# Gate stage of an expert block: weight halves made in eight pieces of 1024 columns instead of two of 4096

### What does this kernel compute?

```python
gate = jax.nn.softmax(x @ Wg + bg, axis=-1)
thr = jax.nn.sigmoid(x @ Wt + bt) * MAX_THRESHOLD
adapted = gate - thr
mask = (adapted >= 0).astype(x.dtype)
w = adapted * mask
s = jnp.sum(w, axis=-1, keepdims=True)
s = jnp.where(s == 0, jnp.ones_like(s), s)
w = w / s
h = jax.nn.gelu(jnp.einsum('td,edf->etf', x, W1) + b1[:, None, :])
eo = jnp.einsum('etf,efd->etd', h, W2) + b2[:, None, :]
out = jnp.einsum('te,etd->td', w, eo)
```

### What does the change do?

The list of weight pieces that the gate stage splits has eight entries of 1024 columns (two experts each) in place of two of 4096. The number of columns, the engines and the order of the program on each engine stay: VectorE makes eight copies before its first addition, and each copy's semaphore lets one subtraction of GpSimd go.

```diff
@@ -2275,9 +2275,11 @@
                         sp.dma_start(b2[:, :], d["b2"]).then_inc(moe_loaded, 16)
                         sp.wait_ge(gate_loaded, 16)
                 layernorm(nc, "ln2_", x, h, center, mean, eps_col[:, :], mod0[:, 4, :], mod0[:, 3, :])
-                moe_gate(nc, "mg_", h, gw[:, 0:9], gw[:, 9:18], ident, w_dram,
-                         [tuple(a[:, :, :].rearrange("q a b -> q (a b)") for a in (w1_full, *w1)),
-                          tuple(a[:, :, :, :].rearrange("q a b c -> q (a b c)") for a in (w2_full, *w2))], moe_loaded, 48)
+                eighths = [tuple(a[:, 2 * n:2 * n + 2, :].rearrange("q a b -> q (a b)") for a in (w1_full, *w1))
+                           for n in range(4)]
+                eighths += [tuple(a[:, 2 * n:2 * n + 2, :, :].rearrange("q a b c -> q (a b c)") for a in (w2_full, *w2))
+                            for n in range(4)]
+                moe_gate(nc, "mg_", h, gw[:, 0:9], gw[:, 9:18], ident, w_dram, eighths, moe_loaded, 48)
             moe(nc, "mo_", x, h, w1, gw[:, 18:50], w2, b2[:, :], w_dram, mod0)
 
         with PhaseMemory(nc, "c_") as c:
```

### Where does the old version spend its time?

How to read it: one execution, slowest core, us unless ns; L and a number is a source line. 1 busy time by engine, 2 the same in 40 slices (tenths; PEclk the granted TensorE clock), 3 DMA queues, 4 the chain that set the end, 5 groups by cost and what they waited for, 6 DMA issues and landing times. The chain is left out here.

```text
span 2231.8 us, 41735 instructions
## 1 busy us (share of the span) xinstructions
PE 1975.7 (89%) x14076; PEld 1242.2 (56%) x14076; DVE 1712.9 (77%) x4337; ACT 1296.4 (58%) x2668; POOL 960.9 (43%) x879
## 2 busy tenths in 40 slices
PE   6968988976999999759999987999998889999976
PEld 3323333335777777337777754666664556666544
DVE  3659999956888888558888847878775977877766
ACT  4954444444666666424444435777776557777765
POOL 0359999922000000353444433545443545544435
PEclk9979999987999999888999988999999999999998
DMA  1023323212111110192202111011010011101000
GB/s 66 3 80 121 105 104 122 76 76 79 39 39 58 57 39 1 74 278 50 58 25 52 27 52 50 18 25 32 18 36 31 0 30 31 24 21 37 19 6 33
DMA packets 44530, 116.71 MB, mean 52 GB/s; under 512 B 5416, under 2 KB 14400, under 8 KB 41856
## 3 DMA queue, kind: packets, MB, share of 16 engines
q1 hardware_dynamic: 44320, 114.06, 16.8%
HBM read 82.71 MB, written 16.12 MB: 44 GB/s over the span
## 5 line engine op out<-in xcount | busy, mean ns | idle before, releaser
L552 DVE TENSOR_TENSOR_SCAN ms_st<-ms_ring,ms_inp 128x1024 f32<-128x1024 f32 x128 | 286.1, 2278 | 3.3 <-ACT ms_ring L508 1.1
L593 PE MATMUL ms_p_y<-ms_st,k_consts 128*128 128x512 f32 x512 | 251.2, 614 | 33.1 <-DVE ms_st L552 32.6
L1741 ACT ACTIVATE at_pr<-at_ms,at_nb,at_rnq 128x128 f32<-128x128 f32 x512 | 246.8, 486 | 3.4 <-DVE at_nb L1840 3.3
L830 ACT ACTIVATE mo_hid<-mo_p_up,b_gw 128x512 f32<-128x512 f32 x256 | 169.7, 693 | 131.5 <-PE mo_p_up L94 130.8
L1798 DVE SCALAR_TENSOR_TENSOR at_turned<-at_p_unit,d_dv,d_tables 128x512 f32<-128x512 f32 x240 | 169.7, 745 | 91.5 <-PE at_p_unit L94 90.9
L508 ACT ACTIVATE ms_ring<-a_delta 128x1024 f32<-128x1024 f32 x128 | 131.7, 1029 | 169.8 <-DVE ms_st L552 169.8
L1311 ACT ACTIVATE ba_pT<-ba_p_t 128x512 f32<-128x512 f32 x240 | 133.3, 596 | 161.9 <-PE ba_p_t L1195 160.0
L1162 POOL TENSOR_SCALAR_AFFINE_SELECT ba_pT<-ba_pT 128x512 f32<-128x512 f32 x224 | 138.8, 637 | 168.6 <-ACT ba_pT L1311 167.4
L593 PEld LDWEIGHTS ms_p_y<-ms_st,k_consts 128*128 128x128 f32 x512 | 88.3, 189 | 194.0 <-DVE ms_st L552 124.0
L87 DVE TENSOR_TENSOR mo_hid_lo<-mo_hid,mo_hid_hi 128x512 fp32r<-128x512 f32 x256 | 173.5, 691 | 15.1 <-ACT mo_hid_hi L834 9.7
L1913 POOL TENSOR_TENSOR at_pr<-at_pr,at_rs 128x256 f32<-128x256 f32 x256 | 167.1, 672 | 32.4 <-DVE at_rs L1848 32.2
(11 more groups left out here) (271 smaller groups left out, 5211.4 us busy)
## 6 DMA issues: line engine op xcount, KB each, us to landing
a_h<-B_scratch SPq DMA_DIRECT2D x32, 512.0 KB
ms_B_rest<-B_scratch SPq DMA_DIRECT2D x32, 512.0 KB, 4.4
mo_wb<-w_scratch SPq DMA_DIRECT2D x8, 2048.0 KB
at_v_mid<-at_v SPq DMA_DIRECT2D x24, 512.0 KB, 4.4
qk_scratch<-c_hi SPq DMA_DIRECT2D x32, 256.0 KB, 4.8
c_kst<-qk_scratch SPq DMA_DIRECT2D x16, 416.0 KB
c_qx<-qk_scratch SPq DMA_DIRECT2D x64, 104.0 KB
bw_w_full<-in_W SPq DMA_DIRECT2D x2, 2048.0 KB
```

The lines of the kernel that those rows point to most:

```text
L552: nc.vector.tensor_tensor_scan(st[:, at % NT, :], ring[at % ND][:, :], inp[:, at % NI, :], 0.0, ALU.mult, ALU.add).then_inc(st_done, 1)
L593: last = nc.tensor.matmul(p_y[:, c, a, :], ident, st[:, at % NT, a * TILE:(a + 1) * TILE], start=False, stop=n == NS - 1)
L830: nc.scalar.activation(hid[:, i, :], p_up[:, i, :], ACT.Gelu_apprx_tanh, bias=bias).then_inc(gelu_done, 1)
L1741: nc.scalar.activation(pr[:, H % RP, c, :], ms[:, H % 2, c, :], ACT.Exp, bias=nb[:, H % 2, c:c + 1], scale=rnq[:, i, 4 * hf + c:4 * hf + c ...
```

### What were the times without the change?

| what | us |
| --- | --- |
| median of 3 runs | 2232.71 (2230.29 to 2236.02) |
| the profiled execution's own time | 2233.48 |
| span of its profile | 2231.8 |
| TensorE busy in the span | 1975.7 (89%) |
| VectorE busy | 1712.9 (77%) |
| ScalarE busy | 1296.4 (58%) |
| GpSimd busy | 960.9 (43%) |

### Faster or slower?

New time over old: 1.0037, so close to no change.

| what | before | after |
| --- | --- | --- |
| median, us | 2233.71 (2230.29 to 2236.02) | 2241.95 (2239.43 to 2244.51) |
| ratio | | 1.0037, 95% interval 1.0025 to 1.005 |
| span of the profile, us | 2231.8 | 2240.4 |

The changed kernel is 8.2 us slower by the medians; the interval of the ratio is 5.6 to 11.2 us.

A forecast was written before the change was run, and what follows sets the result against it. The gate stage, about 30 us that every later stage waits for, was taken to pass its shift on in full: the softmax's opening subtraction ends at 525.4 instead of 517.6, 7.8 us lost, giving 2240.3 us, range 2229.0 to 2243.5.

The forecast's parts named there:

- its own sum: Gate stage: subtraction opening the softmax ends at 525.4 instead of 517.6, 7.8 us lost, reaching the kernel's end in full.
- Each engine holds the other off for a whole instruction: Gate stage: VectorE and GpSimd block each other for whole instructions; the softmax's opening subtraction took 6.30 us that way.
- They take turns: Gate stage: six times a piece (2.25 us) and a cast (0.55) alternate; eighth cast ends about 513.4 instead of 499.8.
- the other course: Gate stage: VectorE runs eight casts in a row, ending near 500; gain about 3 us, 2229.7; no separate chance given.
- The small instructions: Rival for the gate stage: eight small instructions and their semaphores cost the time themselves, ratio 1.003 to 1.004; no chance given.
- The additions behind the casts: Gate stage: logits are added after the eighth cast; first addition to subtraction takes 11.56 us, so the subtraction starts at 525.0.
- The size: Gate stage: 2.35 us per GpSimd piece of 1024 columns, casts ending at about 513.4, 7.8 us lost.

### Why was the prediction right?

The main cause of the loss is that VectorE's casts and GpSimd's subtractions take turns at whole instructions while the logits' additions wait behind the casts. Made as eight pieces the casts covered 17.80 us in place of 4.50, and the gate stage took 40.40 us in place of 32.97: 7.4 us more. The kernel became 8.2 us slower (2233.71 to 2241.95 us, ratio 1.0037, interval 1.0025 to 1.005). The forecast was 2240.3 us, within 2229.0 to 2243.5; its own sum, 7.8 us on top of 2232.71, makes 2240.5.

- **Each engine holds the other off for a whole instruction: right.** It was read from a subtraction of VectorE that ended 0.3 us after GpSimd's piece and from a cast that ended 0.28 us after another. With GpSimd's work left in two pieces of 4096 columns beside eight casts, one cast took 9307 ns and the median one 686. The Trainium skill says the same in "SBUF — State Buffer", section "Who interferes with whom", of VectorE's instructions that need the pair of ports that it shares with GpSimd: whoever issues first gets the pair for the whole instruction, and the other is fully blocked. The Trainium skill also says there that on trn2 a `tensor_reduce` never contends. The trace agrees: the row maximum at the head of the softmax, a `tensor_reduce`, took 0.42 us before, beside GpSimd, and 0.42 after, without it.
- **They take turns: right, but a judgment.** The forecast called this the likeliest course and gave a loss over 0.3% a chance of 0.52; in the other course VectorE runs its casts through and the kernel gains 3 us. The trace of the kernel before couldn't decide it, since there VectorE had only one cast in the queue while GpSimd waited. The median cast after the change took 2824 ns, where 685 is undisturbed: the engine that waits gets the next turn.
- **The small instructions aren't what costs.** With GpSimd held back until the casts were done, the same eight casts took 4.91 us, and the stage 31.77 us.
- **The additions behind the casts turn the delay into a loss: right.** With one addition put behind each cast, the casts covered 18.4 us, and yet the stage took 32.07 us, less than before.
- **The size: right for the stage.** Forecast were a cost of 2.35 us per piece (least measured: 2.351), an end of the casts 18.1 us after the first began (17.80) and a loss of 7.8 us (7.4).
- **What the sum lacked: the start of the band attention.** The forecast let the stage's loss reach the end with nothing added. After the change GpSimd's clearing of a tile there starts 0.04 us ahead of VectorE's two small casts of masks, which then take 3.55 us in place of 0.23. A later cast, which ran into the end of the clearing before (1.27 us), is free of it after the change (0.17), so 2.3 us of loss remain. The kernel before, with six tiny clearings added on GpSimd, collides in the same way (3.55 us; ratio 1.0013, interval 1.0001 to 1.0025), while eight casts beside two subtractions don't: in all the traces here the collision goes with the length of GpSimd's program, not with the pieces as such. With GpSimd held back in the gate stage, the clearing placed behind the casts of masks took the kernel from 1.0012 to 0.9995 of the time before, with intervals that touch. In the changed kernel itself the same wait took the ratio from 1.0037 to 1.003, with overlapping intervals; its size there is read from the trace, not from the times.
- **What stays open.** 7.4 and 2.3 make 9.7 us, where the medians differ by 8.2; that lies within the interval (5.6 to 11.2). That 8.2 lies so near the forecast's 7.8 is luck in part, since the sum left out 2.3 us. Nothing of the change acts in the experts' stage and in the rest of the band attention, yet they took 470.0 to 473.2 and 355.7 to 358.9 us over the traces of the kernels here. For the changed kernel and each kernel of the six experiments, what the gate stage and the start of the band attention gain or lose together in the trace lies within the interval of the measured ratio. Why a longer program starts GpSimd earlier relative to VectorE wasn't tried.

### What carries over to other kernels?

Before splitting work that VectorE hands to GpSimd, look for what stands behind it in VectorE's program: short pieces let GpSimd start early, and from then on nearly every cast waits for a GpSimd piece. Either let GpSimd start when the casts are done, or put the work that others wait for between the casts. Here both took away the loss in the stage (31.77 and 32.07 us, against 32.97 before and 40.40 in plain pieces); neither made the kernel measurably faster than before. And compare the whole trace: instructions added to one engine can shift which of two engines comes first in a stage far behind.

### What was not expected of the hardware?

- The collision at the band attention is decided by less than 0.3 us of start and costs 3.3 us at the casts of masks, 2.3 net. In every trace without the added wait it followed the length of GpSimd's program: with two subtractions in the gate stage the clearing came 0.25 us behind the first cast of masks, with eight, or two and six tiny clearings, 0.03 to 0.04 ahead.
- A VectorE instruction on 128x32 values, 0.18 us by itself, took 2.20 us beside GpSimd's subtractions: its size is no protection. The additions of logits from PSUM (0.20 us) and the `tensor_reduce` took the same beside GpSimd as without it.
